# Earlier batch-1 row sums, in-place tap rounding, rounded turns and a new instruction order in a two-layer graph kernel

**Profile.** One profiled execution on the slowest core, in us unless ns is written; L12 is line 12 of the kernel. 1 busy time (PEld: TensorE's weight loads), 2 busy tenths in 40 slices (PEclk: granted clock), 3 DMA queues, 4 the chain that ended last, 5 costly groups with the idle time before them and its releaser, 6 DMA issues.

```text
span 422.5 us, 7675 instructions
## 1 busy us (share of the span) xinstructions
PE 404.3 (96%) x2576; PEld 354.4 (84%) x2576; DVE 342.1 (81%) x906; ACT 294.9 (70%) x778; POOL 150.6 (36%) x142
## 2 busy tenths in 40 slices
PE   8897999999999999999999999999999999979990
PEld 4684976799889998899889998899989998869870
DVE  5898998598968977788968978788968978689844
ACT  6489967678396757778396756868396856868443
POOL 2676191360415331361315431261305422141213
PEclk9999999999999999999999999999999999999996
DMA  8945030203420152001430152001420000001001
GB/s 303 385 167 174 2 126 6 94 2 63 139 101 0 26 174 101 2 0 40 161 101 0 27 157 100 20 2 38 163 99 2 25 26 1 2 0 51 2 0 50
DMA packets 9445, 30.97 MB, mean 73 GB/s; under 512 B 1088, under 2 KB 1344, under 8 KB 7232
## 3 DMA queue, kind: packets, MB, share of 16 engines
q1 hardware_dynamic: 9408, 30.50, 21.3%
HBM read 26.30 MB, written 4.19 MB: 72 GB/s over the span
## 4 chain that ended last, share of the span: by engine, by line
PE 82%; DVE 8%; ACT 5%; issue 2%; DMA 1%; POOL 1%; SPq 0%; ACTq 0%; DVEq 0%
PE bank_q L1471 13%; PE bank_p L1471 13%; PE bank_s L1382 10%; PE bank_d L1486 3%; PE bank_p L1367 3%; PE bank_p L1368 3%; PE bank_p L1369 3%; PE bank_q L1367 3%; PE bank_q L1369 3%; PE bank_q L1368 3%; PE bank_y L1369 2%; PE bank_y L1368 2%; PE bank_y L1367 2%; PE bank_q L1423 2%; PE bank_d L1369 2%; PE bank_d L1367 2%
## 5 line engine op out<-in xcount | busy, mean ns | idle before, releaser
L321 POOL TENSOR_TENSOR xd<-x1t,nn 128x512 f32<-128x512 f32 x16 | 20.4, 1275 | 88.8 <-ACT nn L634 88.7
L1028 DVE TENSOR_TENSOR e<-e,adj_sb 128x512 f32<-128x512 f32 x64 | 42.4, 682 | 7.7 <-ACT e L575 7.7
L1382 PE MATMUL bank_s<-xt,adj_sb 128*128 128x128 f32 x416 | 48.6, 275 | 0.0
L1382 PEld LDWEIGHTS bank_s<-xt,adj_sb 128*128 128x128 f32 x416 | 47.6, 192 | 0.5 <-issue 0.5
L1033 DVE TENSOR_TENSOR am_lo<-e,am_hi 128x512 fp32r<-128x512 f32 x56 | 37.9, 682 | 10.4 <-ACT am_hi L579 10.4
L575 ACT ACTIVATE e<-bank_d 128x512 f32<-128x512 f32 x64 | 37.4, 586 | 9.8 <-PE bank_d L1486 9.7
L579 ACT ACTIVATE am_hi<-e 128x512 fp32r<-128x512 f32 x56 | 35.1, 631 | 5.4 <-DVE e L1028 5.4
L312 POOL TENSOR_TENSOR cv<-u,x1t 128x512 f32<-128x512 f32 x16 | 20.7, 1317 | 41.8 <-DVE u L1045 41.8
L293 POOL TENSOR_TENSOR norm<-ss,pow_half 128x4 f32<-128x4 f32 x16 | 16.4, 1023 | 47.9 <-ACT squares L507 47.9
L605 ACT ACTIVATE ghn<-bank_d,der 128x512 f32<-128x512 f32 x16 | 10.9, 681 | 30.6 <-PE bank_d L1369 30.6
L1471 PE MATMUL bank_q<-h_hi,conv_hi 128*128 128x260 f32 (+1 forms) x168 | 27.8, 290 | 0.0
(11 more groups left out here) (276 smaller groups left out, 1219.2 us busy)
## 6 DMA issues: line engine op xcount, KB each, us to landing
adj_sb<-in_adj_t SPq DMA_DIRECT2D x16, 1024.0 KB, 5.7
out<-y_out SPq DMA_DIRECT2D x16, 256.0 KB, 6.1
x_rows<-in_x SPq DMA_DIRECT2D x14, 256.0 KB, 3.1
x_ahead<-in_x SPq DMA_DIRECT2D x6, 512.0 KB, 10.8
w_st<-in_w_conv SPq DMA_DIRECT2D x1, 1088.0 KB, 8.1
gru_st<-in_w_gru SPq DMA_DIRECT2D x1, 576.0 KB, 16.2
x_early<-in_x SPq DMA_DIRECT2D x2, 256.0 KB, 5.9
bms<-in_b_ms SPq DMA_DIRECT2D x1, 264.0 KB, 12.4
```

Of the source, the lines that this page charges most:

```text
L1028: dve.tensor_tensor(e[:, i, t, :], e[:, i, t, :], adj_sb[b % 4][:, t, :], ALU.mult).then_inc(S["am_done"], 1)
L1382: last = pe.matmul(support_bank(n)[:, tile(t)], adj_sb[n % 4][:, j, tile(t)], weighted(n)[:, j, :], start=j == 0, stop=j == T - 1)
```

**Timings so far.**

| what | value |
|---|---|
| time, median of 3 | 424.87 us (424.52 to 425.61) |
| the profiled execution's own time | 424.44 us |
| its span | 422.5 us |
| PE busy | 404.3 us (96%), 2576 matmuls |
| DVE busy | 342.1 us (81%) |
| ACT busy | 294.9 us (70%) |
| POOL busy | 150.6 us (36%) |
| chain that ended last, by engine | PE 82%, DVE 8%, ACT 5%, issue 2%, DMA 1%, POOL 1% |

**Task.**

```python
x_tangent = logmap0(x)
support_t = einsum('bij,bjd->bid', adj, x_tangent)
x = layernorm(x + project(expmap0(support_t)))

h = relu(bn1(conv1d(xc, conv1_w, 0)))            # xc: x with channels first
h = bn2(conv1d(h, conv2_w, 8))                   # 17 taps
x_conv = relu(h + xc)
s = x @ w_se.T + b_se                            # 3 features
dist = sq_n + sq_m - 2 * einsum('bnd,bmd->bnm', s, s)
msg = relu(x @ w_msg.T + b_msg)
x_nmp = einsum('bnm,bmd->bnd', exp(-dist), msg)
gi = concat([x_conv, x_nmp]) @ w_ih.T + b_ih;  gh = x @ w_hh.T + b_hh
r = sigmoid(gi_r + gh_r);  z = sigmoid(gi_z + gh_z)
out = layernorm(x + (1 - z) * tanh(gi_n + r * gh_n) + z * x)
```

**Patch.** Row sums come in four waves (batches 0-1, 2-3, 4-7, 8-15) where there were three. The first two weighted row blocks are made on DVE where POOL made them, and one subtraction of the last tail moves from POOL to DVE. Sums of squares of the rows of batches 8 to 11 (`squares_ahead` 2 and 3, which were issued to ACT ahead of the first convolution product) come behind it, and their rows are loaded later, into a buffer of their own. Two groups of taps are rounded straight from where they lie, so the copies `filter_cc` and `filter_pc` fall away. The turns of the features (`main_factors`) are fp32r matmuls with a rounded identity where they were float32 transposes. The last output is written half by ACT and half by DVE, from two banks, in two stores. The order of work is new on all engines, in every pair.

```diff
-PIECES = [0, 5, 10, 15, 20, 28, ALL_TAPS]
-PIECE_OF = [0, 1, 2, 3, 4, 4, 5, 5, 5]
+PIECES = [0, 5, 10, 15, 20, 24, 33, ALL_TAPS]
+PIECE_OF = [0, 1, 2, 3, 4, 5, 5, 6, 6]
...
-WAVES = [0, 1, 4, B]
-AHEAD = WAVES[2]
+
+HALF = T // 2
+WAVES = [0, 2, 4, 8, B]
+AHEAD = 4
...
+        def taps_of(piece):
+
+            if piece == 4:
+                return w2_st[:, 3:TAPS:4, :]
+            if piece == 6:
+                return level1[:, :, 1:8:2, :]
+            return filt[:, PIECES[piece]:PIECES[piece + 1], :]
+
...
-                    sp.wait_ge(S["sum_sq_done"], (AHEAD + CHUNK * (c - 2 - BY_VECTOR)) * T)
-                elif c >= 3:
-                    sp.wait_ge(S["ahead_done"], c - 2)
+                if c in (BY_VECTOR, BY_VECTOR + 1):
+
+                    sp.wait_ge(S["filt_vec"], 2)
+                    sp.wait_ge(S["filt_copy"], 2)
+                    sp.wait_ge(S["conv_lo_done"], 7)
                 b0 = AHEAD + CHUNK * c
-                sp.dma_start(x_ahead[c % 3][:].rearrange("p (b t) d -> p b t d", b=CHUNK),
-                             x[b0:b0 + CHUNK].rearrange("b (p t) d -> p b t d", t=T)).then_inc(S[f"ahead_in{c % 3}"], 16)
+                sp.dma_start(rows_ahead(c).rearrange("p (b t) d -> p b t d", b=CHUNK),
+                             x[b0:b0 + CHUNK].rearrange("b (p t) d -> p b t d", t=T)).then_inc(S[f"ahead_in{c}"], 16)
...
             for k in range(PAIRS):
                 if k < PAIRS - 2:
...
-            sp.wait_ge(S["stored1"], 16 * (B // 2))
+            sp.wait_ge(S["stored1"], 16 * (B // 2 + 1))
...
             def front_xt(n):
+                if n == 2:
+
+                    pool.wait_ge(S["xt_done"], 2)
                 if n in (2, 3):
                     pool.wait_ge(S[f"x_early{n - 2}"], 16)
                 else:
-                    pool.wait_ge(S[f"x_in{n % 2}"], 16 * max(n // 2, 1))
-                pool.wait_ge(S["art_done"], 1 + (n >= WAVES[1]) + (n >= WAVES[2]))
-                if n >= 2:
-                    pool.wait_ge(S["supp_mm"], n if n > 4 else n - 1)
+                    pool.wait_ge(S[f"x_in{n % 2}"], 16 * (n // 2))
+                pool.wait_ge(S["art_done"], 1 + wave_of(n))
+                pool.wait_ge(S["supp_mm"], n if n > 4 else n - 1)
                 pool.tensor_tensor(weighted(n)[:], rows_of(n)[:],
                                    art[:, n * T:(n + 1) * T].unsqueeze(2).to_broadcast([128, T, 128]), ALU.mult
                                    ).then_inc(S["xt_done"], 1)
...
             roots(0)
-            front_xt(0)
             roots(1)
+            front_pow_norm(0)
+            front_xt(2)
+            front_xt(3)
             filter_copies(0)
             channel_rstd()
-            front_pow_norm(0)
-            front_xt(1)
-            front_xt(2)
             front_pow_norm(1)
-            front_xt(3)
             front_pow_rstd(1, 0, T)
             front_pow_norm(2)
             channel_vectors()
             filter_copies(1)
+            front_pow_norm(3)
             front_pow_rstd(2, T, 2 * T)
-            front_pow_norm(3)
             filter_shared()
             sums(0)
...
                 act.wait_ge(S["sum_sq_done"], (1 + i) * T)
                 sum_squares(x_sq[i], x_early[i], (2 + i) * T, T)
-            def filter_cc():
-
-                act.wait_ge(S["prep_w2"], 16)
-                act.activation(filt[:, FIRST_TAP[CC]:FIRST_TAP[CC] + 4, :], w2_st[:, 3:TAPS:4, :], ACT.Copy
-                               ).then_inc(S["filt_cc"], 1)
-
-            def filter_pc():
-
-                act.wait_ge(S["level1_done"], 2)
-                act.activation(filt[:, FIRST_TAP[PC0]:ALL_TAPS, :].rearrange("p (k s) d -> p k s d", k=2),
-                               level1[:, :, 1:8:2, :], ACT.Copy).then_inc(S["filt_pc"], 1)
-
             def filter_high(piece):
                 if piece < 4:
                     act.wait_ge(S["filt_vec"], piece // 2 + 1)
                     act.wait_ge(S["filt_copy"], piece // 2 + 1)
+                elif piece == 4:
+                    act.wait_ge(S["prep_w2"], 16)
+                elif piece == 5:
+                    act.wait_ge(S["filt_pool"], 1)
                 else:
-                    act.wait_ge(S["filt_pool"], 1)
-                    act.wait_ge(S["filt_cc"] if piece == 4 else S["filt_pc"], 1)
-                c = slice(PIECES[piece], PIECES[piece + 1])
-                act.activation(conv_hi[:, c, :], filt[:, c, :], ACT.Copy).then_inc(S["conv_hi_done"], 1)
+                    act.wait_ge(S["level1_done"], 2)
+                act.activation(piece_of(conv_hi, piece), taps_of(piece), ACT.Copy).then_inc(S["conv_hi_done"], 1)
             def conv1_high():
                 act.wait_ge(S["prep_small"], 16)
                 act.activation(c1_hi[:], w_st[:, 0:128], ACT.Copy).then_inc(S["c1_hi_done"], 1)
+                act.wait_ge(S["prep_ident"], 16)
+                act.activation(ident_r[:], ident[:], ACT.Copy).then_inc(S["ident_done"], 1)
             def gru_high(src):
...
                     act.wait_ge(S["filt_copy"], 2)
-                    act.wait_ge(S["filt_pool"], 1)
-                    act.wait_ge(S["filt_cc"], 1)
-                    act.wait_ge(S["filt_pc"], 1)
+                    act.wait_ge(S["conv_lo_done"], 7)
                 act.activation(e[:, b % 2, t, :], bank_d[t % 2][:], ACT.Exp, scale=2.0).then_inc(S["exp_done"], 1)
             def main_am_high(b, t):
                 act.wait_ge(S["am_done"], T * b + t + 1)
+                if b == 2 and t == 0:
+                    act.wait_ge(S["sum_sq_done"], sums_before(len(WAVES) - 2))
                 act.activation(am_hi[:, b % 2, t, :], e[:, b % 2, t, :], ACT.Copy).then_inc(S["amhi_done"], 1)
...
             ln_table()
             sum_rows(0)
             sum_rows(1)
+            sum_early(0)
             logs(0)
-            sum_early(0)
             sum_early(1)
             logs(1)
             front_squares(0)
+            tanh_table()
             front_tanh(0)
-            filter_cc()
+            conv1_high()
+            front_squares(1)
+            front_squares(2)
+            gru_high(0)
             filter_high(0)
+            front_tanh(1)
+            front_squares(3)
+            front_x1(0)
             filter_high(1)
-            front_squares(1)
-            conv1_high()
-            filter_pc()
-            tanh_table()
-            front_tanh(1)
-            front_squares(2)
-            front_x1(0)
-            squares_ahead(2)
-            front_squares(3)
-            filter_high(2)
             front_x1(1)
...
                 small(dve.tensor_tensor(log[:, c], log_up[:, c], log_down[:, c], ALU.subtract))
-                small(dve.scalar_tensor_tensor(log[:, c], log[:, c], 0.5, clipped[:, c], ALU.mult, ALU.mult))
-                small(dve.scalar_tensor_tensor(series[:, c], series[:, c], SERIES[0], log[:, c], ALU.add, ALU.subtract))
-                small(dve.tensor_tensor(series[:, c], series[:, c], small_n[:, c], ALU.mult))
+                small(dve.tensor_tensor(log[:, c], log[:, c], clipped[:, c], ALU.mult))
                 dve.tensor_tensor(art[:, c], log[:, c], series[:, c], ALU.add).then_inc(S["art_done"], 1)
+            def front_xt(n):
+
+                dve.wait_ge(S[f"x_in{n}"], 16)
+                dve.wait_ge(S["art_done"], 1 + wave_of(n))
+                dve.tensor_tensor(weighted(n)[:], rows_of(n)[:],
+                                  art[:, n * T:(n + 1) * T].unsqueeze(2).to_broadcast([128, T, 128]), ALU.mult
+                                  ).then_inc(S["xt_done"], 1)
...
+
             def tail_gate(b):
...
                 dve.wait_ge(S["pow_v2"], number)
                 dve.scalar_tensor_tensor(nbias2[:, a:z], mv2[:, 0, a:z], -0.5, rstd2[:, a:z], ALU.mult, ALU.mult
                                          ).then_inc(S["nb2_done"], 1)
+
+            def tail_out_last(number):
+
+                b = B - 1
+                dve.wait_ge(S["nb2_done"], number)
+                dve.wait_ge(S["stored1"], 16 * (b // 2))
+                for t in range(HALF, T):
+                    dve.tensor_scalar(y_out[1][:, t, :], last_rows(b, t), rstd2[:, T + t:T + t + 1], nbias2[:, T + t:T + t + 1],
+                                      ALU.mult, ALU.add).then_inc(S["out_last"], 1)
             def fill_zeros():
...
                 dve.tensor_scalar(der[:, W_VE:W_VE + 1], vec[:, V_V1:V_V1 + 1], EPS, None, ALU.add).then_inc(S["vec_eps"], 1)
                 dve.tensor_scalar(der[:, W_VE + 1:W_VE + 2], vec[:, V_V2:V_V2 + 1], EPS, None, ALU.add).then_inc(S["vec_eps"], 1)
+            fill_factors()
             fill_zeros()
-            fill_factors()
-            channel_eps()
-            fill_features()
             series_of(0)
             log_in(0)
             art_out(0)
-            fill_pads()
+            front_xt(0)
             series_of(1)
-            filter_level1(0)
+            front_xt(1)
             log_in(1)
             art_out(1)
+            filter_level1(0)
```

(167 more changed lines are left out.)

445 lines of the change are left out of this document (209 added, 236 removed).

**Effect.** Run time stayed within half a per cent, up by 0.31%.

The kernel before takes 425.50 us and the changed one 426.83 us (medians of 20 runs each). The ratio is 1.0031, with a 95% interval of 1.0018 to 1.0044: the changed kernel is slower, by about 1.3 us. Its profiled execution took 425.78 us, with a span of 423.9 us against 422.5.

What follows compares the result with a forecast made beforehand. TensorE was taken to bound the kernel once the first convolution product runs. Terms 4 - 1 + 0.5 + 1.3, nearly 5 us, somewhat more if the start gains all it can, gave 419.5 us, range 415.5 to 424.2.

Steps and rivals of the forecast that it cites:

- The start: Up to the first convolution product: that product about 4 us earlier, up to 1 us given back in waits.
- Batch 1 earlier by 3.5 us, batch 0 later by 1 us: Before the first convolution product: sharing one wave starts batch 0 about 1 us later, batch 1 about 3.5 us earlier.
- The middle: After the first convolution product: TensorE is full, a new order can only lose; cheaper turns leave 0.5 us gained.
- way to a slower kernel: First two pairs delayed by moved squares, half a microsecond wait in each later pair: 428 us; slower by over 0.3%: 0.10.
- The turns: In the middle: turned features as rounded matmuls may run a little faster, 1 us over 64 of them.
- The end: Last 11 us: last subtraction leaves POOL, eight last outputs shared by two engines and begun earlier, about 1.3 us gained.

**Why the prediction was wrong.**

Forecast was 419.5 us, faster than the kernel before; measured was a ratio of 1.0031 (1.0018 to 1.0044), slower. The main cause is two places in the new order of work, each of which puts a short operation that TensorE soon needs behind others in the queue of POOL (the power for the layer norm of batch 1) or of DVE (the subtraction that makes the low part of h). With these two places alone put right the changed kernel took 421.04 us against 426.83, 0.9911 of the kernel before. Nothing else was changed in that run.

That this time would have lain inside the stated range (415.5 to 424.2) does not make the reasoning right. The gain of 4.1 us over the kernel before is made up otherwise than forecast: by the traces about 0.9 us in the start up to pair 0, 1.8 in pairs 2 to 6 and 1.6 in the last pair and the end, less 0.2 in pairs 0 and 1. The forecast's own terms (4 less 1 in the start, 0.5 in the middle, 1.3 at the end) add up to 4.8 us, which from the page's 424.87 gives 420.1; the stated 419.5 took another 0.6 us that it gave no term for.

- **The start: forecast 4 us earlier for the first convolution product, with up to 1 us given back, found 1.55 us later (42.91 against 41.36).** This is the step that failed. It read the path from one engine: the squares of the rows loaded ahead stood in the chain of waits on ACT, so taking them away should move the product by their 4.5 us. ACT was indeed relieved (from 10.00 to 5.45 us busy between 30 and 40 us), but batch 1 also needs DVE and POOL, and there its short steps now stood in worse places. The power for its layer norm waited on POOL from 28.69 to 31.86 us, behind two copies of taps and the power of another batch. With that power alone moved ahead of them, the kernel took 423.63 us, 3.2 us less, and TensorE began the first pair 2.92 us earlier. The diff showed the swap (the power of batch 3's norm now stands in front of the power for batch 1's layer norm), and the prediction never read POOL's order. Even so the first convolution product then came at 40.06 us, 1.30 us earlier than in the kernel before, where 3 to 4 were forecast. So POOL's order is 2.85 us of a miss of 4.6 to 5.6 us. Where the rest went is open in the main; the next point has what the traces show of it.

- **Batch 1 earlier by 3.5 us, batch 0 later by 1 us: right in direction, each about 1 us too hopeful, and worth nothing.** Batch 1's adjacency product began 2.5 us earlier and batch 0's 2.2 us later (11.36 against 9.15). About 1 us of that lies in ACT's order: it squares the rows of batch 2 ahead of the logarithms of batches 0 and 1, whose input was ready at 8.42 us, and so begins them at 9.46 (no run has this turned back). And batch 1's norm reached DVE at 25.12 us, where it had been 23.82: the head start was gone one queue further on. In a run with both places put right and batch 1 ahead of the tap work its layer norm came 2 us earlier, counted from the first adjacency product, and a wait on the norm of batch 3 took that too: 423.18 us, no better than the 421.04 without that reordering.

- **The middle: "a new order can only lose" was right, and the loss was left too small.** The price given to the turns and the order together was a gain of 0.5 us. Pairs 2 to 6 lost 0.24 us each, 1.18 us together, though the turns had become cheaper. A subtraction that takes 0.69 us (the low part of h) was put behind statistics and so ran into a multiply on POOL; it took 1.52 us and TensorE waited. With the subtraction ahead of the statistics a pair took 47.46 us instead of 48.05 and the kernel 423.94 us, 2.9 us less. The prediction named a wait of half a microsecond in each later pair in its way to a slower kernel, with 428 us: that wait was there, at 0.49 us in five pairs. The other half of that way, squares that delay the first two pairs, was not: these took 44.49 and 47.76 us where they had taken 44.60 and 47.82.

- **The turns: forecast about 1 us for 64 of them, worth 2 us where they can be seen.** Made as rounded matmuls they take 0.24 us from start to start for four, where the float32 transposes took 0.35 to 0.44. Put back to transposes in the kernel whose subtraction stands ahead of the statistics, they cost 1.95 us (425.89 against 423.94) and 0.36 us a pair. Put back in the changed kernel they cost 0.5 us (427.33 against 426.83, with intervals that overlap), and nothing in a pair with the wait: what TensorE saved there it stood idle for.

- **The end: forecast 1.3 us earlier, found 1.1 us** from the last gate matmul to the end (9.59 against 10.71), and 0.5 us more inside the last pair. The last subtraction takes 0.69 us on DVE where it took 1.26 on POOL, and the last outputs, 2.90 us on ACT alone, are now 1.50 on ACT and then 0.81 on ACT beside 0.73 on DVE. This step held by the traces; it was not run by itself, so how the 1.1 us divides between the subtraction and the shared outputs is not shown.

Put together by the traces: +2.05 us in the start, +1.0 in pairs 0 to 6, -1.66 in the last pair and the end, which is the +1.4 us of the span.

**What to carry to other kernels.**

When an engine is relieved, follow the batch that needs the time through every other queue before counting the gain: POOL, busy 38% of the changed kernel's span, was busy 9.60 us of 10 between 25 and 35 us, and there it held back a four-element operation for 3.2 us. In a diff that reorders, look first for short operations with a long chain behind them that now stand behind longer ones, on the lightly loaded engines too. And a saving on the bound engine is worth nothing in a stretch where that engine waits for another: undo it with and without the wait to see which is the case.

**What the runs showed of the hardware that was not expected.**

- **A DVE operation with two inputs in SBUF was held while POOL ran a multiply.** The subtraction of 128x512 took 0.69 us alone and 1.52 us when it began 0.06 us behind POOL's multiply, which ended at 189.61, 0.54 us before it. The four-element `nbias` of batch 1's layer norm took 1.22 us instead of 0.16 and ended at 34.12, 0.02 us behind POOL's 1.26 us multiply. The Trainium skill (SBUF — State Buffer, SBUF: two separate sides) has the ports that the two share as "an **exclusive lock**, not a bandwidth split", held for the whole instruction; the traces agree, with these two numbers.
- It also goes the other way: in the changed kernel POOL's power of four elements took 1.01 us at 21.05 us, but 1.92 us at 24.01, where DVE was making the taps (a 1.22 us operation with two inputs from 23.85).
- **A gap ahead of the first product cost twice in one execution.** In the profiled execution of the kernel with both places put right the rows of batch 2 landed late, ACT squared them ahead of the logarithms of batches 0 and 1, and the first adjacency product began at 14.06 us instead of 11.36. TensorE stood idle for 2.82 us after the dummy matmuls. The granted clock, 1.00 up to 14 us, was then 0.73 on average from 14 to 16 us and 0.50 (1.2 GHz) from 16 to 18, and the product took 5.44 us where it takes 3.81. That execution took 424.61 us, where eight of ten took 420.35 to 421.64. That the gap brought the clock down is read from the order of events in this one trace. First the product's line of the PE timeline, then the busy time by stretch, columns as above:

```profile
14.06 5.44 PE L1437 MATMUL bank_s<-xt,adj_sb 128*128 128x128 f32 x32 [2.82 <-DVE xt L898]
```

```profile
14.00:16.00 2.00, 1.94 (x13) 1.97 (x14) 1.66 (x11) 0.00 (x0) 1.42 (x1) 0.73 1.11 446
16.00:18.00 2.00, 2.00 (x11) 2.00 (x11) 1.79 (x10) 0.31 (x2) 0.00 (x0) 0.50 0.99 365
```
